# A four-layer mixer on one core: quantised layer without GpSimd, last expert layer in three chunks

**Profile.** One profiled execution on the slowest core, in us unless ns is written; L12 is line 12 of the kernel. 1 busy time (PEld: TensorE's weight loads), 2 busy tenths in 40 slices (PEclk: granted clock), 3 DMA queues, 4 the chain that ended last, 5 costly groups with the idle time before them and its releaser, 6 DMA issues.

```text
span 873.5 us, 12708 instructions
## 1 busy us (share of the span) xinstructions
PE 608.9 (70%) x3418; PEld 498.0 (57%) x3418; DVE 594.4 (68%) x1446; ACT 455.1 (52%) x1012; POOL 300.1 (34%) x285
## 2 busy tenths in 40 slices
PE   6568999999999976588000037775657888989940
PEld 5458987779777765466000025553545667777740
DVE  6777776666666535769597967688755667777742
ACT  4644665456555423477642847664424545555530
POOL 0777742003700064000365001055653516060624
PEclk9998999999999997989555567767757899999985
DMA  9939432113311021000000040000201324343421
GB/s 339 329 109 312 152 99 62 32 44 79 93 45 28 22 73 33 1 1 0 0 0 0 0 144 1 0 28 22 79 30 37 94 67 116 92 125 109 122 69 57
DMA packets 69042, 66.49 MB, mean 76 GB/s; under 512 B 8434, under 2 KB 58610, under 8 KB 68980
## 3 DMA queue, kind: packets, MB, share of 16 engines
q1 hardware_dynamic: 60788, 48.80, 18.1%
q0 software_dynamic: 8192, 16.92, 6.8%
HBM read 31.70 MB, written 33.99 MB: 75 GB/s over the span
## 4 chain that ended last, share of the span: by engine, by line
PE 45%; DVE 25%; ACT 13%; issue 8%; DMA 4%; POOL 3%; SPq 0%; DVEq 0%; POOLq 0%; ACTq 0%
PE bank L576 4%; PE bank L555 3%; PE bank L564 3%; DMA xg<-xrows 3%; PE bank L510 3%; PE bank L556 3%; PE bank L557 3%; PE bank L869 2%; ACT gate_s L1079 2%; PE bank L511 2%; PE bank L512 2%; DVE gate_s L1660 2%; PE bank L596 2%; POOL hrow L1936 2%; POOL hsrow L1979 2%
## 5 line engine op out<-in xcount | busy, mean ns | idle before, releaser
L1936 POOL DMA_INDIRECT hrow<-yrows,idx x64 | 61.0, 954 | 171.4 <-DMA yrows<-ysb 152.8
L1979 POOL DMA_INDIRECT hsrow<-yrows,idx x64 | 60.8, 950 | 100.7 <-DMA yrows<-ysb 82.4
L1924 POOL DMA_INDIRECT xrows<-hrow,idx x64 | 66.7, 1043 | 40.6 <-DVE idx L1321 21.4
L576 PE MATMUL bank<-wall,hT_hi 128*128 (+1 forms) x255 | 78.5, 342 | 0.5 <-DVE ysb L1446 0.5
L1968 POOL DMA_INDIRECT xrows<-hsrow,idx x64 | 62.9, 983 | 44.1 <-DVE idx L1321 23.2
L869 PE MATMUL bank<-wall,hT_hi 128*128 x184 | 66.8, 363 | 15.1 <-DVE hT_lo L1845 10.3
L684 PE MATMUL bank<-con,tiny 128*1 128x128 f32 x5 | 1.8, 352 | 95.3 <-DVE tiny L1589 95.3
L1435 DVE SCALAR_TENSOR_TENSOR h<-bank,xg,silu 128x352 f32<-128x352 f32 x85 | 49.4, 581 | 23.6 <-PE bank L557 12.0
L1840 DVE TENSOR_TENSOR h<-bank,gelu 128x256 f32<-128x256 f32 x92 | 38.9, 423 | 35.5 <-ACT gelu L1222 32.2
L555 PE MATMUL bank<-wall,xg_hi 128*128 x170 | 59.7, 351 | 4.0 <-DVE xg_lo L1421 4.0
L986 ACT ACTIVATE silu<-bank,xg 128x352 f32<-128x352 f32 x85 | 47.3, 557 | 24.9 <-PE bank L557 24.6
(11 more groups left out here) (333 smaller groups left out, 2041.0 us busy)
## 6 DMA issues: line engine op xcount, KB each, us to landing
yrows<-ysb SPq DMA_DIRECT2D x177, 64.0 KB
xrows<-zeros SPq DMA_DIRECT2D x9, 792.0 KB, 9.2
xg<-xrows SPq DMA_DIRECT2D x20, 256.0 KB
xg<-xrows SPq DMA_DIRECT2D x19, 264.0 KB
wall_raw<-in_w_up SPq DMA_DIRECT2D x8, 352.0 KB, 10.0
xrows<-zeros SPq DMA_DIRECT2D x4, 680.0 KB
tok<-in_x SPq DMA_DIRECT2D x4, 512.0 KB, 8.2
wall_raw<-in_w SPq DMA_DIRECT2D x2, 1024.0 KB, 6.9
```

The costliest lines, as they stand in the source:

```text
L576: last = pe.matmul(y, hT_hi[0:rows, n % 2, at], weights(n, rows, DOWN0 + 2 * P * c, 2 * P), start=(c == 0), stop=(c == 2))
L1924: nc.gpsimd.indirect_dma_start(out=xrows[c], out_offset=bass.IndirectOffsetOnAxis(ap=idx[:, k, s:s + 1], axis=0), in_=hrow[:, s, :], in_of ...
L1936: nc.gpsimd.indirect_dma_start(out=yg[:, k, s - STEP0[c], :], out_offset=None, in_=yrows[c], in_offset=bass.IndirectOffsetOnAxis(ap=idx[:, ...
L1979: nc.gpsimd.indirect_dma_start(out=yg3[:, k, s - 8 * c, :], out_offset=None, in_=yrows3[c], in_offset=bass.IndirectOffsetOnAxis(ap=idx[:, ...
```

**Timings so far.**

| | before |
|---|---|
| median of three runs | 875.79 us |
| time of the profiled execution / its span | 875.44 / 873.5 us |
| PE busy | 608.9 us (70%) |
| DVE busy | 594.4 us (68%) |
| ACT busy | 455.1 us (52%) |
| POOL busy | 300.1 us (34%) |
| chain that ended last, by engine | PE 45%, DVE 25%, ACT 13%, issue 8%, DMA 4%, POOL 3% |
| granted TensorE clock, mean | 0.853 |

**Computes.**

```python
# layer 1, feed-forward part: every act_qdq takes the largest |x| of the whole tensor
x = act_qdq(x)                                   # 16 bits, x = LSTM states
up = act_qdq(x @ lpbq_dequant(w_up).T)
gate = act_qdq(x @ lpbq_dequant(w_gate).T)
sig = fixed_qdq_u16(jax.nn.sigmoid(gate))
gate = act_qdq(gate * sig)
o = act_qdq(gate * up)
return o @ lpbq_dequant(w_down).T
...
# layer 3: recurrence over the steps, then top-2 of 8 experts, capacity CAP per expert
gate = sigmoid(h @ Wh.T + z_t @ Wz.T + b); h = tanh(h * leak + gate * z_t)
...
top_v, top_i = top_k(x @ Wg.T, 2); gates = softmax(top_v)
h = einsum('ecd,edf->ecf', exp_batches, W1); inp, gate = split(h, 2)
exp_out = einsum('eci,eid->ecd', gelu(inp) * gate, W2)
out = segment_sum(where(keep, gates, 0) * gathered, tok)
```

**Modification.** In the quantised layer GpSimd does nothing any more. ScalarE takes the constant off the gate rows (`unshifted`), and DVE rounds the up rows, four blocks ahead of the sigmoid stage and four ahead of the product stage. The gate's factor is worked out before the up rows' factor, and the sigmoid table is loaded while ScalarE waits for it.

In the last layer the chunks are 12, 16 and 4 steps (31, 39 and 15 tiles, 85 in all). The first is routed in block 5 of `layer2`, the second in block 9, the third among the first tiles. The gather target becomes a ring of four quads. ScalarE copies the high halves of two experts' up weights per block instead of one, and GpSimd computes all low halves before its first scatter.

```diff
-STEPS3 = [8, 8, 8, 8]
+STEPS3 = [12, 16, 4]
+STEP03 = [0, 12, 28]
...
-QUAD3_AT = {CHUNK_TILE3[c + 1] + 12 + 8 * j: 2 * c + j for c in range(CHUNKS3 - 1) for j in range(2)}
+CHUNK3_OF = [c for c in range(CHUNKS3) for _ in range(STEPS3[c] // BS)]
+QUAD3_AT = {CHUNK_TILE3[c + 1] + 12 + 8 * j: STEP03[c] // BS + j for c in range(CHUNKS3 - 1) for j in range(STEPS3[c] // BS)}
+QUAD3_AT = {n: q for n, q in QUAD3_AT.items() if n < NTT3 + 3}
+ROUTE_AT = {(STEP03[c] + STEPS3[c]) // BS + 2: c for c in range(CHUNKS3 - 1)}
...
-        yg3 = hsrow[:, 0:16, :].rearrange("p (k s) d -> p k s d", k=2)
+        yg3 = [hsrow[:, 8 * q:8 * q + 8, :].rearrange("p (k s) d -> p k s d", k=2) for q in range(4)]
...
-                if tail and i >= 4 and i % 2 == 0:
-                    counted3(i // 2 - 2)
+                if i in ROUTE_AT:
+                    counted3(ROUTE_AT[i])
...
                 if n == 6:
-                    counted3(3)
+                    counted3(CHUNKS3 - 1)
...
+            def unshifted(i, rounds, signal):
+
+                at = gate_s[:, block_of(i, 3 * N)]
+                act.wait_ge(gt_done, rounds)
+                nc.scalar.activation(at, at, ACT.Identity, bias=col(NMAG)).then_inc(signal, 1)
+
+            nc.scalar.activation(col(WARM), col(EPS_RMS), ACT.Sigmoid)
             act.wait_ge(factor_done, 2)
             rounded(0, KG)
+            unshifted(0, 1, g_done)
+            sigmoid(0, 0)
             rounded(1, KG)
-            for i in range(NB):
-                if i + 2 < NB:
-                    rounded(i + 2, KG)
+            for i in range(1, NB):
+                if i + 1 < NB:
+                    rounded(i + 1, KG)
+                unshifted(i, i + 1, g_done)
                 sigmoid(i, i % 2)
...
             def high_weights3(e):
-                if 0 <= e < E:
-                    act.wait_ge(l1w_in, 48)
-                    nc.scalar.copy(up3_hi[:, e, :], up3_raw[:, e, :]).then_inc(w1_hi_done, 1)
-                if e == 4:
+                for expert in range(2 * e, 2 * e + 2):
+                    if 0 <= expert < E:
+                        act.wait_ge(l1w_in, 48)
+                        nc.scalar.copy(up3_hi[:, expert, :], up3_raw[:, expert, :]).then_inc(w1_hi_done, 1)
+                if e == 3:
...
-            for at, scale, factor in ((slice(0, NB), SU, KU), (slice(NB, 2 * NB), SG, KG)):
+            for done, at, scale, factor in ((2, slice(NB, 2 * NB), SG, KG), (3, slice(0, NB), SU, KU)):
                 m = whole_max(maxima[:, at])
...
-                link(dve, dve.tensor_scalar(col(factor), col(TMP), col(SX), None, ALU.mult))
-            dve.nop().then_inc(factor_done, 1)
+                dve.tensor_scalar(col(factor), col(TMP), col(SX), None, ALU.mult).then_inc(factor_done, 1)
+                dve.wait_ge(factor_done, done)
+
+            def round_up(i):
+
+                at = up_s[:, block_of(i, 3 * N)]
+                dve.tensor_scalar(at, at, col(KU), MAGIC, ALU.mult, ALU.add).then_inc(ut_done, 1)
+
+            for i in range(4):
+                round_up(i)
...
+            for i in range(4, NB):
+                round_up(i)
             outer(0)
...
-                if tail and i >= 4 and i % 2 == 0:
-                    pick_steps(i // 2 - 2)
+                if i in ROUTE_AT:
+                    pick_steps(ROUTE_AT[i])
...
             layer2(NB, main=False, ahead=False)
-            for j in range(BS):
-                recur(NB - 1, j)
+            layer2(NB + 1, main=False, middle=False, ahead=False)
...
-            pool.wait_ge(factor_done, 2)
-            for i in range(NB):
-
-                at = gate_s[:, block_of(i, 3 * N)]
-                pool.wait_ge(gt_done, i + 1)
-                nc.gpsimd.tensor_scalar(at, at, 1.0, -MAGIC, ALU.mult, ALU.add).then_inc(g_done, 1)
-            for i in range(NB):
-
-                at = up_s[:, block_of(i, 3 * N)]
-                nc.gpsimd.tensor_scalar(at, at, col(KU), MAGIC, ALU.mult, ALU.add).then_inc(ut_done, 1)
...
             def gather3(q):
-                c, r = q // 2, (len(PARTS) + q) % RING
-                if q % 2 == 0:
+                c, r = CHUNK3_OF[q], (len(PARTS) + q) % RING
+                if q * BS == STEP03[c]:
                     for t in range(4):
                         pool.wait_ge(y_out[t], 16 * len(range(t, NTT + CHUNK_TILE3[c + 1], 4)))
-                    need(pool, orow_done, q)
+                if q >= 4:
+                    pool.wait_ge(orow_done, q - 3)
...
-            for e in range(4):
+            for e in range(E):
                 pool.wait_ge(w1_hi_done, e + 1)
                 nc.gpsimd.tensor_tensor(up3_lo[:, e, :], up3_raw[:, e, :], up3_hi[:, e, :].bitcast(F32),
                                         ALU.subtract).then_inc(w1_lo_done, 1)
+            pool.wait_ge(w2_hi_done, 1)
+            nc.gpsimd.tensor_tensor(down3_at[:, :, :, 1, :], down3_raw[:, :, :, 1, :],
+                                    down3_at[:, :, :, 0, :].bitcast(F32), ALU.subtract).then_inc(w2_lo_done, 1)
             pool.wait_ge(rows_zeroed[2], 16 * len(ZERO3_PIECES))
-            scatter3(0)
...
-            scatter3(2)
-            scatter3(3)
             for c in range(CHUNKS3):
-                pool.wait_ge(scattered3[c], 32 * (8 + (STEPS_OF[c] if c < CHUNKS else 0)))
+                scatter3(c)
+            for c in range(CHUNKS3):
+                pool.wait_ge(scattered3[c], 32 * (STEPS3[c] + (STEPS_OF[c] if c < CHUNKS else 0)))
             for q in range(NB):
                 gather3(q)
```

More of the change, by code:

```diff
@@ L78 @@
 GROUP3_AT = {n - 2: g for g, n in enumerate(FIRST3)}
-QUAD3_AT = {CHUNK_TILE3[c + 1] + 12 + 8 * j: 2 * c + j for c in range(CHUNKS3 - 1) for j in range(2)}
+CHUNK3_OF = [c for c in range(CHUNKS3) for _ in range(STEPS3[c] // BS)]
+QUAD3_AT = {CHUNK_TILE3[c + 1] + 12 + 8 * j: STEP03[c] // BS + j for c in range(CHUNKS3 - 1) for j in range(STEPS3[c] // BS)}
+QUAD3_AT = {n: q for n, q in QUAD3_AT.items() if n < NTT3 + 3}
+ROUTE_AT = {(STEP03[c] + STEPS3[c]) // BS + 2: c for c in range(CHUNKS3 - 1)}
+MOST3 = max(STEPS3)
 WCOL3 = 1536
@@ L87 @@
 EARLY = 524
-CONSTS = [("ident", 128), ("before", 128), ("ones", 128), ("of8", 96), ("of12", 96), ("tile_no", 32)]
+CONSTS = [("ident", 128), ("before", 128), ("ones", 128), ("of8", 128), ("of16", 128), ("of12", 96), ("of4", 32), ("tile_no", 40)]
 ROW = P + 4
@@ L250, in mixer_kernel @@
             ("ysb3", [P, 4, P], F32), ("rows3_pad", [P, 1792], F32), ("orow", [P, 2, BS, P], F32)])
-        yg3 = hsrow[:, 0:16, :].rearrange("p (k s) d -> p k s d", k=2)
+        yg3 = [hsrow[:, 8 * q:8 * q + 8, :].rearrange("p (k s) d -> p k s d", k=2) for q in range(4)]
         small3 = sig_s[:, 1, :]
         pick3 = small3[:, 0:512].rearrange("p (k s e) -> p k s e", k=2, s=S)
[L254 to L258, removed]
+        place3 = [small3[:, 512 + E * at:512 + E * (at + n)].rearrange("p (e s) -> p e s", e=E) for at, n in zip(STEP03, STEPS3)]
+        slot3, sel3 = small3[:, 768:896], small3[:, 896:1024]
+        cnt3 = small3[:, 1024:1024 + 9 * E].rearrange("p (k e) -> p k e", e=E)
+        pos3 = small3[:, 1096:1160].rearrange("p (k s) -> p k s", k=2)
+        tiles3, tile3_f = small3[0:1, 1160:1480], small3[0:1, 1480:1520]
         wall3_e = wall3[:].rearrange("p (e w) -> p e w", e=E)
@@ L264, in mixer_kernel @@
         xrows3 = [nc.dram_tensor(f"xrows3{c}", (NT3[c] * P, P), F32).ap() for c in range(CHUNKS3)]
-        yrows3 = yrows + [nc.dram_tensor("yrows3", (NT3[3] * P, P), F32).ap()]
+        yrows3 = [nc.dram_tensor(f"yrows3{c}", (NT3[c] * P, P), F32).ap() for c in range(CHUNKS3)]
         (params_in, late_in, consts_in, wdown_in, l1w_in, w2_in) = map(
@@ L284, in mixer_kernel @@
         y_out = [sem(f"y_out{r}") for r in range(4)]
-        scattered3 = scattered + [sem("scattered3")]
+        scattered3 = scattered + [sem(f"scattered3{c}") for c in range(CHUNKS, CHUNKS3)]
         hs_turned, hsrow_done, idx3_done, tids3_done, turned3, turned3_hi, turned3_lo = map(sem, [
@@ L426, in _ @@
             sp.dma_start(l1_raw, l1w).then_inc(l1w_in, 16)
-            sp.wait_ge(factor_done, 4)
+            sp.wait_ge(factor_done, 5)
             for half in range(2):
@@ L437, in load_rows3 @@
                 r, first = (len(GROUPS) + g) % 3, first - TID03[c]
-                sp.wait_ge(scattered3[c], 32 * (8 + (STEPS_OF[c] if c < CHUNKS else 0)))
+                sp.wait_ge(scattered3[c], 32 * (STEPS3[c] + (STEPS_OF[c] if c < CHUNKS else 0)))
                 if g >= 3:
@@ L737, in logits @@
                 pe.wait_ge(rstate_done, b * BS + BS + 1)
-                if b % 2 == 0:
-                    need(pe, idx3_done, b // 2)
+                if b * BS in STEP03:
+                    need(pe, idx3_done, STEP03.index(b * BS))
                 for t in range(b * BS, b * BS + BS):
@@ L1085, in sigmoid @@
                                      ACT.Sigmoid, scale=col(SG)).then_inc(sig_done, 1)
+            def unshifted(i, rounds, signal):
```

(99 more changed lines are left out.)

**Forecast.** The prediction took DVE to limit the quantised layer's sigmoid stage and tiles followed by serial gathers to set the last layer's end. Sum: 875.8 - 10 - 8 - 3 = 855 us, range 843 to 868.

**Effect.** The edit saved 3.1% of the run time.

The changed kernel took 847.38 us (845.37 to 847.96), against 874.62 us before in the same session: a ratio of 0.969, 95% interval 0.965 to 0.974. In a second session it took 843.96 us, against 872.32 us for the kernel before, ratio 0.968 (0.962 to 0.974). The profiled execution took 846.88 us with a span of 844.9 us.

The account below looks back on a forecast made before the run.

Parts of the forecast that it names:

- Quantised layer: Sigmoid stage: DVE limits at 5.6 us per block; without GpSimd, ScalarE's three passes take 4.7 to 5.0 us; net -10 us.
- the earlier start: Quantised layer: gate factor one cross-partition maximum earlier, 2 to 3 us; sigmoid table loaded ahead, 1.3 us.
- The up rows cost DVE 1 to 1.3 us each, half hidden: Quantised layer: eight up-row passes cost DVE some 1 to 1.3 us each, hidden half behind first, half behind next ScalarE passes.
- Last layer: Last layer: end set by five quads of gathers after tile 70, 50 us; -10 us, less 2 us for stalls.
- 22 tiles earlier: Last layer: the final gathers start at tile 70 instead of 92, at about 1.84 us per tile; -40 us.
- three more quads: Last layer: five quads of gathers follow tile 70 where two followed tile 92, 10 us each; +30 us.
- 2 us for stalls: Last layer: 2 us taken off the gain for stalls at the 16-step chunk, whose 32 scatters must land before its first tile.
- Between the two: Blocks between quantised and last layer: one routing fewer saves, earlier low halves of weights crowd GpSimd; -3 us, an estimate.
- The way to slower: Late 16-step routing delays first tile 12 us, scatters stall tile 32 by 10, quantised gain lost: about 882 us; slower 0.04.

**Why the prediction was right, and which terms were mis-sized.**

The forecast was 855 us, range 843 to 868, as the sum of -10 us in the quantised layer, -8 us in the last layer and -3 us in the blocks between. Measured were 847.4 us, faster by 27 us (3.1%), inside the range. The main cause stands: the gain is a sum of three stages, by marks in the traces before and after 8.9 us in the quantised layer, where DVE no longer shares the stage with GpSimd and starts sooner; 7.2 us between, with one routing fewer and the weight halves earlier; and 12.4 us in the last layer, where the final gathers start 41.7 us earlier and take 29.3 us longer. No stage gave back what an earlier one had won. Of the terms one was 1 us too large and two were over 4 us too small.

**Quantised layer: DVE was the limit at 5.6 us per block, and ScalarE's three passes of 4.7 to 5.0 us become it; -10 us.** The mechanism was right. DVE's three operations fell from 5.6 to 4.45 us per block by their means, and ScalarE runs almost without a break, 4.64 us from block to block where the chain took 5.4 before. With this layer alone put back the kernel took 856.9 us, a ratio of 0.980 where the change has 0.969: about 10 us. With the earlier gate factor and the sigmoid table kept and only GpSimd's passes put back, the kernel took 850.1 us beside 844.0 for the changed kernel in the same session, and the stage ended 5.0 us later than in the changed kernel and 3.9 us earlier than before. So a little over half of the gain comes with GpSimd's silence, in which DVE's product takes 1.75 us instead of 2.48 and its rounding 0.96 instead of 1.38; the rest is the earlier start (ScalarE's first pass begins 2.5 us sooner, and the table load of 1.3 us is out of the way). The page "SBUF — State Buffer" of the Trainium skill (section "SBUF: two separate sides") says that DVE and GpSimd take their shared port pair as an exclusive lock, and that DVE contends for it with an operation that has two inputs in SBUF or runs in a 2-port performance mode. The trace agrees: the product with two such inputs was stretched, and the maximum over one stayed at 1.74 us on both sides. The rounding has one input and was stretched as well, at times from 0.96 to 2.22 us; in which mode it ran no trace shows.

**The up rows cost DVE 1 to 1.3 us each, half hidden.** They took 1.02 us each in the four passes ahead of the sigmoid stage, and no wait for them shows on the chain; the sum had put them at nothing.

**Last layer: tiles end the chain at tile 70, then five quads of gathers; -8 us.** The mechanism was right; that its first number was met is in part luck. The forecast was 22 tiles earlier (-40 us), three more quads (+30 us), 2 us for stalls. Measured: tile 70 was stored and the next gather began 142.9 us after the first tile, where the last gathers before began after 184.6 us: -41.7 us. But the 22 tiles left out of this path had taken 36.6 us, 1.66 each and not 1.84; 6.2 us more came from the first 70 tiles, which ran faster than before (139.4 us against 145.6) and for which the forecast had nothing; about 1 us was lost again before the gathers. Gathers and combining took 58.4 us against 29.1: +29.3. That makes 12.4 us, not 8: the forecast was too small by 1.7 us in the tiles and by 0.7 us in the gathers, and its 2 us for stalls did not come. With four chunks of eight put back, the last layer took 212.3 us again and the whole 861.5, so the chunks bring it; the ring of four quads and the order of the weights leave at most 1.5 us. The faster first tiles go with the small last chunk: in each of five profiles with 4 steps in it tile 70 was done by 139.4 us, in each of three with 8 steps not before 144.2.

**Between the two: one routing fewer, weights earlier, -3 us.** Right in sign, mis-sized: 7.2 us. In proportion this is the largest miss, and it had no row under it. With three routings in this stage instead of two (four chunks of eight steps) it was 3 to 5 us longer; with the old order of the weight halves, 3 to 5 us longer. Together that is 6.5 us against the first profile of the changed kernel and 9.8 against the second, for gains of 7.2 and 8.8. The forecast had taken the earlier weights for a cost. They are one, too: beside GpSimd's subtractions DVE loses 5 us in block 4, and the chain goes through that stall. With the old order the same subtractions held a step of the recurrence for 8.76 us, also on the chain. So the gain is a longer stall exchanged for a shorter one, and in the times it is not clear of noise: the old order took 848.6 us, ratio 0.971 beside 0.969.

**The way to slower: a stall at tile 32 and a late first tile, about 882 us.** It did not come: the first tile of the 16-step chunk ran about 65 us after the first, and the 32 scatters had ended by then (the last scatter of all three chunks began at 686.3 us, 43 us after the first tile). Its own terms, 12 and 10 us and the quantised layer's 10, would have brought 855 us to 885 or 887.

What stays open: chunks of 12, 12 and 8 steps, also 85 tiles, took 840.8 us (ratio 0.961, 0.958 to 0.964). Its tail was 30 us shorter as computed, but its tiles ran as slowly as in the other kernels with 8 steps in the last chunk, so that the last layer took 200.2 us in the profile, no less than with 12, 16 and 4. Whether the routing of 8 steps among the first tiles slows them, or the granted clock (a mean of 0.83 against 1.00 from 10 to 20 us after the first tile), was not tried. Nor is it settled whether this kernel is the faster one: the medians differ by 3 to 7 us, but its profiled execution took 843.9 us, as one of the changed kernel's did.

**What to carry to other kernels.**

Where tiles stream on one engine and a slow, serial gather follows each chunk, write down for every chunk its last tile's end plus all gathers still to come; the latest of these is the end, and a smaller last chunk helps only until an earlier one's gathers overtake it. When an engine is taken off a shared resource, price the neighbour's operations by how they run alone, not by how they ran beside it. Split a gain by marks that both traces have, and count tiles between them: here a forecast of 40 us met 41.7, of which only 36.6 were the tiles that it spoke of.

**What the runs showed of the hardware.**

- A DVE operation can be held for as long as GpSimd runs: an operation of 8 elements per partition took 4.41 us instead of 0.18 beside one GpSimd subtraction of 4.49 us, and one of 128 elements, recorded from 0.45 us ahead of them, took 8.76 us instead of 0.35 beside four back-to-back subtractions (2.49 us for two, then 4.50 and 1.26). By the Trainium skill, section "SBUF: two separate sides" of "SBUF — State Buffer", the pair is held for a whole instruction; here one DVE operation ended only after four in a row. It is not always so: beside eight back-to-back passes of GpSimd over the up rows (19.75 us) no DVE operation took over 2.96 us.
- GpSimd pays too: its pass over the gate rows took 1.5 us alone at first (three in 4.49 us), and from 1.47 to 2.48 us once DVE worked beside it; the passes over the up rows, all beside DVE, took 2.49 us on average.
- The distance of two indirect gathers of 128 rows in a row was 1.24 to 1.28 us in every kernel here, but for one or two of up to 1.39 us, with 0.94 us busy in most, both while the tiles ran and behind the last of them.
